# Cross-attention and a routed feed-forward layer: half of the shared steps behind the routed steps, in plain fp32

**Trace summary.** How to read it: one execution, slowest core, us unless ns; L and a number is a source line. 1 busy time by engine, 2 the same in 40 slices (tenths; PEclk the granted TensorE clock), 3 DMA queues, 4 the chain that set the end, 5 groups by cost and what they waited for, 6 DMA issues and landing times.

```text
span 287.8 us, 6432 instructions
## 1 busy us (share of the span) xinstructions
PE 233.0 (81%) x2266; PEld 169.4 (59%) x2266; DVE 175.2 (61%) x433; ACT 134.8 (47%) x324; POOL 99.7 (35%) x188
## 2 busy tenths in 40 slices
PE   0587999999999996999989991499999999795000
PEld 0455566667666673678868780377777777573000
DVE  4467777888878865449379992023334555658752
ACT  1426786787867847441546100133334666461000
POOL 5443413230320202021777777000000006765771
PEclk9957999999999999699999998589999999999555
DMA  6903164382656925185532322569899999998752
GB/s 212 344 2 109 65 231 163 130 278 105 205 206 235 351 88 179 42 284 208 221 110 100 104 95 105 182 173 283 252 285 278 262 294 291 317 344 279 237 146 73
DMA packets 41935, 56.59 MB, mean 197 GB/s; under 512 B 3888, under 2 KB 37424, under 8 KB 40880
## 3 DMA queue, kind: packets, MB, share of 16 engines
q1 hardware_dynamic: 30128, 39.40, 41.5%
q0 software_dynamic: 3072, 8.39, 9.3%
q10 hardware_dynamic: 8704, 8.39, 8.6%
HBM read 34.15 MB, written 22.02 MB: 195 GB/s over the span
## 4 chain that ended last, share of the span: by engine, by line
PE 58%; POOL 14%; DMA 11%; DVE 7%; issue 6%; ACT 2%; SPq 1%; POOLq 0%; DVEq 0%; ACTq 0%
PE bank L1492 11%; POOL x_slots L564 11%; PE bank L1145 10%; PE banks L1269 7%; PE banks L1279 6%; PE banks L1508 5%; PE bank L1259 5%; DMA y_slots<-after_x 3%; DMA xt_all<-x_slots 3%; PE bank L1149 3%; PE bank L1409 2%; DMA x_all<-in_x 2%; PE bank L1423 2%; DVE mx L772 1%; POOL after_whi L573 1%
## 5 line engine op out<-in xcount | busy, mean ns | idle before, releaser
L772 DVE TENSOR_REDUCE mx<-bank 128x4 f32<-128x512 f32 x64 | 41.9, 685 | 13.1 <-PE bank L1259 12.0
L615 ACT ACTIVATE before_w<-banks 128x512 f32<-128x512 f32 x64 | 37.9, 609 | 20.2 <-PE banks L1269 20.1
L573 POOL DMA_INDIRECT after_whi<-y_slots,idx x24 | 23.3, 969 | 68.2 <-DMA y_slots<-after_x 59.9
L1094 DVE TENSOR_TENSOR after_x<-bank,after_x 128x128 f32<-128x128 f32 x32 | 9.3, 292 | 50.8 <-ACT after_x L716 49.5
L711 ACT ACTIVATE after_wlo<-bank 128x512 f32<-128x512 f32 x32 | 19.1, 597 | 36.4 <-PE bank L1145 36.3
L564 POOL DMA_INDIRECT x_slots<-x_all,idx x28 | 28.0, 999 | 8.6 <-issue 8.2
L1259 PE MATMUL bank<-before_w,before_w 128*128 128x512 f32 x64 | 28.4, 465 | 2.8 <-DVE mx L772 1.5
L1269 PE MATMUL banks<-before_w,before_w 128*128 128x512 f32 x64 | 29.2, 464 | 0.7 <-ACT before_w L615 0.5
L480 POOL TENSOR_TENSOR terms<-stats 128x2 f32<-128x2 f32 (+1 forms) x10 | 2.0, 201 | 64.0 <-DVE stats L757 64.0
L1100 DVE COPY after_x<-banks 128x512 f32<-128x512 f32 x32 | 21.8, 683 | 1.2 <-issue 0.6
L1145 PE MATMUL bank<-ident,xt_all 128*128 128x128 f32 x64 | 12.4, 323 | 11.5 <-DMA xt_all<-x_slots 11.5
(11 more groups left out here) (203 smaller groups left out, 501.8 us busy)
## 6 DMA issues: line engine op xcount, KB each, us to landing
x_slots<-before_sil SPq DMA_DIRECT2D x8, 1024.0 KB, 4.8
w_all<-gate_up SPq DMA_DIRECT2D x8, 1024.0 KB, 5.0
y_slots<-after_x ACTq DMA_DIRECT2D x32, 256.0 KB
w_all<-down SPq DMA_DIRECT2D x8, 512.0 KB, 6.1
xt_all<-x_slots SPq DMA_DIRECT2D x16, 256.0 KB
after_so_far<-x_slots SPq DMA_DIRECT2D x8, 256.0 KB
after_sel<-x_slots SPq DMA_DIRECT2D x8, 256.0 KB
after_sil<-in_L_ffn_Wd SPq DMA_DIRECT2D x32, 64.0 KB
```

The costliest lines, as they stand in the source:

```text
L573: nc.gpsimd.indirect_dma_start(out=got[b % 4][:, k * D:(k + 1) * D], out_offset=None, in_=y_slots[0:last * QROWS], in_offset=bass.Indirect ...
L615: nc.scalar.activation(Pr[g], ST_ps[g % 2][:], exp, scale=SCALE).then_inc(a_exp, 1)
L772: nc.vector.tensor_reduce(mx[par][:, J * g:J * g + J], S_ps[g % 2][:].rearrange("p (j t) -> p j t", j=J), AX_X, ALU.max).then_inc(v_max, 1)
```

**Old kernel.**

| | before |
|---|---|
| median of 3 runs | 292.05 us (289.01 to 292.61) |
| the profiled execution's own time | 289.7 us |
| its span | 287.8 us |
| TensorE busy | 233.0 us, 81% of the span |
| VectorE busy | 175.2 us, 61% |
| ScalarE busy | 134.8 us, 47% |
| GpSimd busy | 99.7 us, 35% |
| chain that ended last | TensorE 58%, GpSimd 14%, DMA 11%, VectorE 7% |

**Task.**

```python
x = x + xattn(layernorm(x), ctx)          # 8 batches x 128 tokens x 256, 32 heads of 8, 8 key/value groups
f = layernorm(x)
h1 = gelu(f.mean(tokens) @ te_W1.T + te_b1)
dom = softmax(h1 @ te_W2.T + te_b2) @ affinity.T          # one row of 64 for each batch
logits = f @ Wr.T + 0.5 * dom                             # 64 experts
topk_idx = top_k(logits + router_bias, 4)                 # the router's choice, needs nearly full fp32
w = softmax(logits)[topk_idx]; w = w / (w.sum() + 1e-8)
out = sum_k w[k] * (silu(f @ Wg[e_k]) * (f @ Wu[e_k])) @ Wd[e_k]     # routed, hidden width 64
for i in range(2):                                        # shared, hidden width 256 each
    out += (silu(f @ Sg[i]) * (f @ Su[i])) @ Sd[i]
x = x + out
```

**Change tried.** The split into high and low parts goes: the shared weights are packed on the host and loaded in one transfer, the transposed tokens are kept once (`x2T`), gate, up and the router's logits are plain fp32 products. For the second half of the tokens the domain shares are added on top of the logits in the same PSUM bank (`DOM_ps[1]` is `LG_ps[1]`), and the choice reads that bank. Shared steps 4 to 7 are issued behind the routed steps: the gate of step 4 between the last routed gate/up and the last routed down product, the rest after it. VectorE takes their `hidden` before the sums of batches 3 to 6, adds the half's shared rows before the last batch's sums, and `ACC[1]` moves to banks 0 and 1. Outputs 4 to 6 are stored after that addition. Buffers that lay on the split weights move; routed down weights from the ninth tile on are loaded over the fixed experts' down weights.

```diff
-        ACC = [bank[2:4], bank[4:6]]
+        ACC = [bank[2:4], bank[0:2]]
-        DOM_ps = [bank[0][:, HW:], MB[:, HW:]]
+        DOM_ps = [bank[0][:, HW:], bank[4][:, 0:HW]]
...
-            for u in range(2):
-                load_unit(u, u, *shared(u))
+            sp.dma_start(shared_w[:], shared_d).then_inc(arrived["shared"], 16)
...
             def store_out(b):
-                sp.wait_ge(v_out, b + 1)
+                if b < HB:
+                    sp.wait_ge(v_out, b + 1)
+                elif b < B - 1:
+                    sp.wait_ge(v_z, 2 + (b - HB) // 2 + 1)
+                else:
+                    sp.wait_ge(v_out, HB + 1)
...
                 if tile % 4 == 0:
                     wait(sp, wd_in[j % 4], 64 * (j // 4))
+                    if 2 * j >= own:
+                        sp.wait_ge(pe_y, j + 1)
...
             sp.wait_ge(v_gate, gate_step("rows of their experts"))
-            sp.wait_ge(pe_D, SHARED_STEPS)
...
-            def split(i, u, n_raw):
-
-                pool.wait_ge(raw_in[i], n_raw)
-                pool.wait_ge(a_whi, u + 1)
-                nc.gpsimd.tensor_tensor(wlo[u], raw[i][:, 0:2 * D], whi[u].bitcast(F32), ALU.subtract).then_inc(g_wlo, 1)
...
-                        nc.vector.tensor_tensor(x2lo[:, :, bass.ds(k * T, T)], O_ps[1][:, 0:D].rearrange("p (c t) -> p c t", c=NC),
-                                                x2hi[:, :, bass.ds(k * T, T)].bitcast(F32), ALU.subtract).then_inc(v_x2lo, 1)
...
             def choose(h):
                 r = batches(h)
+                if h == 1:
+                    dve.wait_ge(pe_dom, 2)
+                logits = lg[:, r] if h == 0 else by_batch(DOM_ps[1])
...
             hidden(2, 0)
             domains_in(1)
-            logits_sum(1)
             domains_out(1)
             domains_turned(1)
-            logits_whole(1)
             choose(1)
             hidden(3, 1)
+            logits_whole(1)
             largest_logit()
             for part in range(4):
                 place(1, part)
-            hidden(4, 0)
             experts_of_tiles()
-            hidden(5, 1)
+            rows_left(0)
             rows_of_experts()
...
-            rows_left(0)
-            rows_left(1)
...
+            left = {HB - 1: 4, HB: 5, HB + 1: 6, HB + 2: 7}
             for t in range(QUADS + 3, max(SUM_AT) + 1):
-                combine(*SUM_AT[t])
+                b, k = SUM_AT[t]
+                if k == 0 and b in left:
+                    hidden(left[b], left[b] % 2)
+                if (b, k) == (B - 1, 0):
+                    rows_left(1)
+                combine(b, k)
...
-            def product(out_, w_hi, w_lo, r_hi, r_lo, chunks, first, last_):
-                n_ = 3 * len(chunks)
-                i = 0
-                for c in chunks:
-                    for w, r in ((w_hi, r_hi), (w_hi, r_lo), (w_lo, r_hi)):
-                        ins = mm(out_, w(c), r(c), start=(first and i == 0), stop=(last_ and i == n_ - 1))
-                        i += 1
-                return ins
+            def gate_or_up(v, m):
+                half, u = divmod(v, SHARED_UNITS)
+                bank_, free, done = ((G_ps[half], a_sil, pe_G), (U_ps[half], v_su, pe_U))[m]
+                pe.wait_ge(arrived["shared"], 16)
+                wait(pe, free, v)
+                if v == SHARED_UNITS:
+                    pe.wait_ge(a_xs, QUADS - 1 + m)
+                for c in range(NC):
+                    last = mm(bank_[:], wgu[u][:, m * D + c * P:m * D + (c + 1) * P], x2T[:, half, c, :],
+                              start=(c == 0), stop=(c == NC - 1))
+                last.then_inc(done, 1)
...
-                    parts = [(c, xs) for c in range(NC) for xs in (x2hi, x2lo)]
-                    for k, (c, xs) in enumerate(parts):
-                        last = mm(LG_ps[h][:, i * 2 * E:(i + 1) * 2 * E], xs[:, c, t], wrT_hl[:, c].rearrange("p m e -> p (m e)"),
-                                  start=(k == 0), stop=(k == len(parts) - 1))
+                    for c in range(NC):
+                        last = mm(LG_ps[h][:, i * E:(i + 1) * E], x2T[:, h, c, i * T:(i + 1) * T], wrT[:, c * E:(c + 1) * E],
+                                  start=(c == 0 and (h == 0 or i == 0)), stop=(h == 0 and c == NC - 1))
...
-            for v in range(EARLY + 1, SHARED_STEPS):
-                shared_gate(v)
-                shared_up(v)
-                if v == EARLY + 2:
-                    tiles_in_a_row()
-                shared_down(v - 1)
-            shared_down(SHARED_STEPS - 1)
+            shared_down(3)
+            tiles_in_a_row()
...
+                if t == QUADS + 1:
+                    shared_gate(SHARED_UNITS)
                 if 0 <= t - 2:
                     slots_down(t - 2)
+            shared_up(SHARED_UNITS)
+            for v in range(SHARED_UNITS + 1, SHARED_STEPS):
+                shared_gate(v)
+                shared_up(v)
+                shared_down(v - 1)
+            shared_down(SHARED_STEPS - 1)
```

More of the change, by code:

```diff
@@ L36 @@
 SHARED_STEPS = 2 * SHARED_UNITS
+SHARED_WIDTH = SHARED_UNITS * 3 * D
 EARLY = 3
@@ L79, in of_round @@
     places = tuple(p for p in PLACES if (h, p) != (1, ("place so far", HB - 1)))
-    first = ((LOGITS,) + DOMAINS[:3], DOMAINS[:3] + (LOGITS,))[h]
-    chosen, placed = (tuple((name, h) for name in names) for names in (first + DOMAINS[3:] + ("logits",) + CHOICE, places))
+    first = ((LOGITS,) + DOMAINS + ("logits",) + CHOICE, DOMAINS + CHOICE + ("logits",))[h]
+    chosen, placed = (tuple((name, h) for name in names) for names in (first, places))
     return chosen + (LARGEST if h else ()) + placed
@@ L99, in gate_step, with build @@
     return GATE.index(name) + 1
-def build(nc, x, ctx_d, first_d, rest_d, Wd, Sg, Su, Sd, gate_up_d, down_d, ident_d, out):
+def build(nc, x, ctx_d, first_d, rest_d, shared_d, Wd, gate_up_d, down_d, ident_d, out):
     x_slots = nc.dram_tensor("x_slots", (SLOTS, D), F32, kind="Internal").ap()
@@ L120, in build @@
         O_ps, MA, MB = bank[4:6], bank[6], bank[7]
-        G_ps, U_ps = bank[0], bank[1]
-        ACC = [bank[2:4], bank[4:6]]
+        G_ps, U_ps = [bank[0], MA], [bank[1], MB]
+        ACC = [bank[2:4], bank[0:2]]
         LG_ps = [MA, bank[4]]
@@ L135, in build @@
         zeros = sb("zeros", [P, HEADS, 2])
[L136 to L147, removed]
+        ex = sb("ex", [P, B * E])
+        inc = sb("inc", [P, B * E])
+        sm = sb("sm", [P, B * E])
+        shared_w = sb("shared_w", [P, SHARED_WIDTH])
+        wgu = [shared_w[:, i * 2 * D:(i + 1) * 2 * D] for i in range(SHARED_UNITS)]
+        wsd = [shared_w[:, (2 * SHARED_UNITS + i) * D:(2 * SHARED_UNITS + i + 1) * D] for i in range(SHARED_UNITS)]
+        steps_at = nc.sbuf_base
+        steps_all = sb("steps_all", [P, 12 * D])
         w_at = nc.sbuf_base
@@ L176, in build @@
         krep = of_w(GROUPS * STRIP, F32R)
+        first_at = nc.sbuf_base
         first_w = sb("first_w", [P, FIRST_WIDTH])
@@ L204, in build @@
         x2n = sb("x2n", [P, D])
[L205 to L208, removed]
+        x2T = sb("x2T", [P, 2, NC, HALF])
+        got_low = sb("got_low", [P, 2 * TOPK * D])
         xmT = sb("xmT", [P, NC, B])
@@ L265, in build @@
         mark = sb("mark", [P, P], F32R)
[L268 to L273, removed]
+        of_steps, of_first = carve("of_steps", steps_at), carve("after_first", first_at)
+        got = [got_low[:, i * TOPK * D:(i + 1) * TOPK * D] for i in range(2)] + [of_first(TOPK * D) for i in range(2)]
+        same = carve("of_weights", steps_at + 4 * 8 * D)(HB * TOPK * E)
+        own = 8
         of_x, of_so_far, of_sel = carve("after_x", x_at), carve("after_so_far", so_far_at), carve("after_sel", sel_at)
         xt = [xt_all[:, i * 2 * D:(i + 1) * 2 * D] for i in range(2)] + [of_so_far(2 * D), of_sel(2 * D)]
-        xTs = [of_lo(2 * D) for i in range(2)]
-        gu_ring = [[of_lo(GU) for k in range(4)] for i in range(2)]
+        xTs = [of_steps(2 * D) for i in range(2)]
+        gu_ring = [[of_steps(GU) for k in range(4)] for i in range(2)]
         ysb = [of_x(2 * D) for i in range(3)]
@@ L280, in build @@
         hT = [of_x(P) for i in range(2)]
-        arrived = {n: sem(f"arrived_{n}") for n in ("ident", "first", "rest")}
+        arrived = {n: sem(f"arrived_{n}") for n in ("ident", "first", "rest", "shared")}
         x_first, x_rest = sem("x_first"), sem("x_rest")
         ctx_first, ctx_rest = sem("ctx_first"), sem("ctx_rest")
-        wsd_in = sem("wsd_in")
-        raw_in = [sem(f"raw_in{i}") for i in range(2)]
         zero_in, x_scattered, out_stored = sem("zero_in"), sem("x_scattered"), sem("out_stored")
@@ L300, in build @@
         pe_x, pe_gu, pe_y = (sem(f"pe_{n}") for n in ("x", "gu", "y"))
[L302 to L304 removed]
+        a_xcT, a_qkv, a_V, a_kT, a_qT, a_qm, a_exp, a_O, a_attnT, a_x2T = (
+            sem(f"a_{n}") for n in ("xcT", "qkv", "V", "kT", "qT", "qm", "exp", "O", "attnT", "x2T"))
```

(124 more changed lines are left out.)

47 lines of the change are left out of this document (12 added, 35 removed).

**Forecast.** TensorE was to set the pace to about 138 us, then GpSimd's 32 scatters; at the end, moved steps finish some 0.5 us after the last gather lands. 292.0 less 2 plus 1.5 is about 291.5; predicted 291.0 us, range 285.5 to 297.5.

**After the run.** Run time went up by 1.2%.

| | before | after |
|---|---|---|
| median of the timed runs | 289.32 us (10 runs, 286.55 to 292.61) | 292.90 us (10 runs, 289.63 to 296.86) |
| ratio after/before | | 1.0119, 95% interval 1.0064 to 1.0173 |
| the profiled execution's own time | 289.7 us | 289.69 us |
| its span | 287.8 us | 287.9 us |
| TensorE busy | 233.0 us | 236.0 us |

The change makes the kernel slower by 1.2%, some 3.5 us. The ratio leaves out executions that lie more than 1.5% above the fastest of their kernel; the medians are over all of them.

The account below looks back on a forecast made before the run.

Parts of the forecast that it names:

- the 1.5 us lost at the end: End of the kernel: moved steps finishing some 0.5 us after the last gather's landing, plus allowance for a lower-clock restart; 1.5 us.
- The end of TensorE's work 0.5 us behind the gathers: Behind the routed steps: from 267.7 us, about 15 us of TensorE and 1.3 us of adds, ending at 284.0 us.
- Plain fp32 is no cheaper: Shared products: four plain products of 512 columns take about 3.1 us, against 2.98 us for twelve split ones.
- Moving the steps out of the scatters' stretch frees nothing: Before the routed steps: GpSimd's 32 scatters set the pace, 40 us that stay; TensorE idles after about 173 us.
- Two microseconds gained before the scatters: Before the scatters: each batch's vector subtraction, half the logits' products and the weight splitting leave the path; 2 us gained.
- VectorE holds the second moved step up until 267.7 us: Behind the routed steps: VectorE finishes the first moved step only after the third batch's sums; the U bank holds the second.
- The clock: Moved steps: a lower-clock restart may add 2 us; slower rival, half clock throughout, 15 us become 28, 301 us; slower 0.16.

**Why the prediction was wrong.**

The forecast was 291.0 us from a base of 292.05 us, a slight gain; measured was a loss of 1.2% (292.90 against 289.32 us). The range held the time, and by luck: the base was the median of three runs and 2.7 us above that of ten. The forecast's own sum was base less 2 us plus 1.5 us (it makes 291.5 us, and 291.0 was said); from 289.32 us it gives 288.8 us, 4.1 us too little. Both terms failed: the 2 us gained in front measured as nothing, and the 1.5 us lost at the end measured as some 3.5 us (4.2 us between the medians of the change and of the kernel with the four steps put back in front, 295.07 and 290.86 us, in one batch).

**Main cause.** The four shared steps behind the routed steps put TensorE on the path that sets the end. From the first moved gate product to the last moved down product it worked 22.0 us, one routed down product of 0.6 us among them, with 0.09 us of rest (260.22 to 282.24 us in one trace, 263.16 to 285.18 us in another). VectorE can add the second half's shared rows only after that, in 1.4 us, and so the last sums started 2.0 and 3.2 us after the last gathered rows had landed. With the four steps put back in front of the routed steps, and everything else of the change kept, the ratio to the kernel before was 0.9996 (0.9948 to 1.0045). With the steps left behind and eight of their products taken away it was 1.0013 (0.9973 to 1.0052) and the kernel ended on the gathers; with eight products more the span grew by 6.9 us, what they take, and the median by 3.6 us.

**The end of TensorE's work 0.5 us behind the gathers: wrong, and this is the step that failed for the loss.** The forecast let VectorE come to the first moved step at 267.7 us, then had 15 us of TensorE and 1.3 us of additions left, which gives 284.0 us, against gathered rows that land at 283.6 us; with a share for the clock it took 1.5 us. In both traces of the change TensorE worked another 16.8 us from the moment VectorE came to that step (265.43 to 282.25 us and 268.36 to 285.20 us). Put into the forecast's own sum, with its 1.3 us, that is 285.8 us, 2.2 us behind the landing, which is what the traces show (2.0 and 3.2 us).

**Plain fp32 is no cheaper: right, and undersized.** This is where the 15 us came from. The estimate took 1.54 us for the four down products of a step and doubled it for four products of twice the width. They take 1.73 us, and four products of 512 columns 3.43 us instead of 3.1: the 1.54 us ran to the start of a product of the other kind, which held the missing 0.19 us. A step is 5.16 us and not 4.6, and four are 20.6 us and not 18.5. The Trainium skill's page "FP8 and Floating Point Precision", section "TensorE Precision Notes", says that true FP32 makes four passes through the array. If a split fp32r product is one pass, which no run here shows, a plain product would cost four times as much by that rule; the trace has 0.86 us against 0.234 us for 512 columns, 3.7 times, and so roughly agrees.

**The two parts of the change add up badly.** In front of the routed steps the 0.64 us that a plain step takes more than a split one (5.16 against 2.98 + 1.54 us) cost nothing, since TensorE waits there anyway (7.3 us are left in the trace with the plain steps put back). Behind them they stand on the path that ends last: four times 0.64 us are 2.6 us, an estimate, about the 2.0 to 3.2 us by which TensorE and the addition behind it were late. Whether four split steps could have been moved without a loss was not run.

**Moving the steps out of the scatters' stretch frees nothing: right.** GpSimd issues 32 scatters there, one every 1.27 us. With 17.9 us less of TensorE work the stretch from the first scatter to the last took 40.7 us, where it had taken 40.3.

**Two microseconds gained before the scatters: wrong.** The term was put together from a vector subtraction for each batch, half of the logits' products and the weight splitting. The kernel with all of that and without the move is no faster than the kernel before, 0.9996 with some 1.4 us to either side. In the profiled executions the first scatter stood at 138.39 us before and 137.49 us after, but between 137.9 and 140.5 us in four others with nearly the same code up to that point, so one trace can't show a gain of 1 us there. What eats the expected gain was not isolated. Two candidates are in the traces: gate and up in plain fp32 take 3.43 us for a step against 2.8 to 3.0 us split, also in the steps that run in the pipeline, and the first scatter of the second half now waits for its slot numbers (0.75 us idle before it, where 0.30 us is the usual gap).

**VectorE holds the second moved step up until 267.7 us: wrong.** VectorE came to the first moved step's product at 265.43 us in the first trace, where the routed steps had ended earlier than in the kernel before, and at 268.36 us in the second, and TensorE waited 0.09 us in both. In the first trace this error and the undersized products cancelled: the last sums were forecast for 284 us and 283.67 us is what it has. That agreement is luck too.

**The clock.** The forecast feared a restart at the lower clock inside the moved steps. It stayed at full speed there (1.00 from 260 to 280 us in both traces of the change). The drop came earlier, in the routed steps of the second trace, after a load that was 1.59 us late: 0.50 of full speed from 250 to 252 us. The Trainium skill's page "TensorE: Matmul & The Clock Gate", section "HAM oscillation — how this bites in real kernels", describes TensorE falling back to the lower clock while it waits for DMA. The trace agrees only in part: a late load came first here too, but the wait was shorter than those of the page's example, and the first entry behind it still ran at full speed (0.74 us, as elsewhere), so that the clock fell when TensorE was working again.

**What the forecast left out.** It treated the end of the routed steps as a fixed time. Now 22 us of TensorE work begin where the routed steps end, so every delay of them reaches the end: in two traces whose gathers began within 0.1 us of each other the moved steps began 2.9 us apart and the kernel ended 2.9 us apart. The gathers would have passed on less of it, but not nothing, for they wait for the routed steps' stores: the last one was issued 1.7 us apart (278.89 and 280.58 us). That this makes the timed runs lose 3.5 us and not the 2.0 us of the first trace is drawn from two traces; no run isolates it.

**What to carry to other kernels.**

Work may seem free where it stands because its engine waits there anyway. Then there is nothing to save by moving it; the question is only whether the new place can hide it. Add up the engine's whole block in the new place and compare its end with the chain that ends the kernel now, and count what has to follow the block (here the addition of the shared rows). Take the price of an operation from a row where an operation of the same kind comes next: the start of a different one can come too early and hide part of the price. A form that is slower but hidden in one place can be what shows in another.

If an engine was done long before the end, some of its lateness was absorbed; give it a block of work behind its last stage and its delays reach the end of the kernel. A suspected block can be tested from both sides: shorten it until the time stops falling, and lengthen it to see how much of the added work shows.

**What the runs showed of the hardware.**

- TensorE's granted clock fell to half after an idle gap of 1.59 us followed by full work (0.78 from 248 to 250 us, 0.50 from 250 to 252 us). Gaps of 0.63 and 1.12 us between 247 and 252 us in the kernel before, and one of 1.15 us in the kernel with the longer moved steps, left it at full speed. These are single executions.
- A plain fp32 product of 512 columns takes 0.86 us and one of 256 columns 0.43 us at the full granted clock, 2.4 GHz, as two entries each in the trace; an fp32r product of 512 columns takes 0.234 us.
- Most indirect transfers of 128 rows of 1 KB keep GpSimd for 0.94 to 0.97 us with 0.30 us before the next, some for 1.0 to 1.5 us. The 32 scatters took 40.3 us from the first issue to the last before and 40.7 us after, though TensorE worked 17.9 us less beside them. Gathers take the same with the DMA engines at a share of 1.02 (250 to 262 us) and of 0.57 (262 to 280 us, both in the first trace of the change).
